# Token layout s = 4p + t in place of s = 128t + p in a three-stage transformer block

### Which function is being tuned?

```python
# x: (32, 512, 256) f32, 16 heads of 16 channels
def ffn(x):            # x_prev: the token before, zeros ahead of the first
    xr = mu_r * x + (1 - mu_r) * x_prev;  xk = mu_k * x + (1 - mu_k) * x_prev
    return sigmoid(xr @ W_r.T) * (square(relu(xk @ W_k.T)) @ W_v.T)
def attn(x):           # sequence of 512 tokens; q, k, v = x @ Wq, x @ Wk, x @ Wv by heads
    energy = einsum('nahd,nbhd->nab', q, k)
    attention = softmax(energy / sqrt(16), axis=2)
    return einsum('nab,nbsd->nasd', attention, v).reshape(N, S, 256) @ Wo + bo
x = x + 0.5 * ffn(layernorm(x))
x = x + attn(layernorm(x))
x = x + 0.5 * ffn(layernorm(x))
```

### What does the change do?

The tokens are laid out as s = 4p + t: partition p holds four neighbouring tokens. A half of x or out is then one piece of 2 KB in each partition, where it was two of 1 KB; the last two stores stay at 1 KB pieces. The transposes write every fourth column of PSUM, so that the turned tile stands in order of the sequence as before. The products that give tokens on partitions need their left side by tiles: the high splits of the mixes and of the heads write, and the low splits read and write, with four elements at a distance of 128 elements (512 bytes) innermost.

```diff
-    x_t = x.rearrange("b (t p) c -> b p t c", p=P)
-    out_t = out.rearrange("b (t p) c -> b p t c", p=P)
+    x_t = x.rearrange("b (p t) c -> b p t c", p=P)
+    out_t = out.rearrange("b (p t) c -> b p t c", p=P)
...
+        def in_order(columns):
+            return columns[:, :, :].rearrange("p n (q t) -> p n q t", t=T) if len(columns.shape) == 3 \
+                else columns.rearrange("p (q t) -> p q t", t=T)
+
+        def by_tile(columns):
+            return columns[:, :, :].rearrange("p n (t q) -> p n q t", t=T) if len(columns.shape) == 3 \
+                else columns.rearrange("p (t q) -> p q t", t=T)
...
-            eng.tensor_tensor(mix_l[s][j][:, :, :], mix[s][j][:, :, :], mix_h[s][j][:, :, :].bitcast(F32),
+            eng.tensor_tensor(by_tile(mix_l[s][j]), in_order(mix[s][j]), by_tile(mix_h[s][j]).bitcast(F32),
                               ALU.subtract).then_inc(mixed_l[j][MIX_LOW_BY[j][q]].sem, 1)
...
-            copy(heads_t_h[:, :, :], heads_t[:, :, :]).then_inc(heads_t_h_made[HEADS_HIGH_BY[b]].sem, 1)
+            copy(by_tile(heads_t_h), in_order(heads_t)).then_inc(heads_t_h_made[HEADS_HIGH_BY[b]].sem, 1)
...
-                    done = pe.transpose(ps[:, c * S + t * P:c * S + (t + 1) * P], z[:, t, c * P:(c + 1) * P], ident)
+                    done = pe.transpose(in_order(ps[:, c * S:(c + 1) * S])[:, :, t], z[:, t, c * P:(c + 1) * P], ident)
...
-                act.activation(mix_h[s][j][:, c, :], mix[s][j][:, c, :], ACT.Copy).then_inc(mixed_h[j].sem, 1)
+                act.activation(by_tile(mix_h[s][j][:, c, :]), in_order(mix[s][j][:, c, :]), ACT.Copy).then_inc(mixed_h[j].sem, 1)
...
-                dve.tensor_tensor(heads_t_l[:, :, :], heads_t[:, :, :], heads_t_h[:, :, :].bitcast(F32),
+                dve.tensor_tensor(by_tile(heads_t_l), in_order(heads_t), by_tile(heads_t_h).bitcast(F32),
                                   ALU.subtract).then_inc(heads_t_l_made.sem, 1)
```

### What does the profiler show before the change?

The page is one execution under the profiler, slowest core; times in us unless marked ns, Lnnn a source line. Parts: engine busy times, 40 slices in busy tenths (PEclk is TensorE's granted clock), DMA queues, the critical chain, the costliest instruction groups (busy, mean ns, idle before and its releaser), DMA issues.

```text
span 151.5 us, 3604 instructions; the slowest of 8 cores (148.7 to 151.5 us)
## 1 busy us (share of the span) xinstructions
PE 141.6 (93%) x1038; PEld 131.8 (87%) x1038; DVE 120.9 (80%) x288; ACT 100.9 (67%) x173; POOL 64.1 (42%) x52
## 2 busy tenths in 40 slices
PE   6956999999999999989999999999999999999990
PEld 6956679799978999978999888999979999989990
DVE  0069999998995879996988989789777799978674
ACT  3017999999894996205993167694576977799520
POOL 1033566584565660973309637800054604700040
PEclk9999999999999999999999999999999999999999
DMA  3999500000000000000000000000000000007015
GB/s 78 200 337 297 191 14 2 0 0 4 0 0 4 2 2 0 2 4 0 0 0 4 0 2 4 0 0 0 4 2 0 2 4 0 0 12 266 2 69 208
DMA packets 5825, 6.52 MB, mean 43 GB/s; under 512 B 560, under 2 KB 4912, under 8 KB 5808
## 3 DMA queue, kind: packets, MB, share of 16 engines
q1 hardware_dynamic: 5248, 5.90, 12.5%
q10 hardware_dynamic: 560, 0.40, 1.3%
HBM read 4.20 MB, written 2.10 MB: 42 GB/s over the span
## 4 chain that ended last, share of the span: by engine, by line
PE 82%; DMA 4%; ACT 4%; DVE 4%; issue 3%; POOL 1%; DVEq 0%; ACTq 0%; POOLq 0%
PE ps_c L327 12%; PE ps_a L327 11%; PE ps_d L341 8%; PE ps_d L397 7%; PE ps_c L335 7%; PE ps_a L335 6%; PE ps_c L312 5%; DMA res<-in_x 4%; PE ps_b L304 4%; PE ps_b L327 4%; PE ps_a L461 3%; PE ps_b L335 3%; PE ps_c L318 2%; PE ps_b L312 2%; PE ps_a L304 2%
## 5 line engine op out<-in xcount | busy, mean ns | idle before, releaser
L845 POOL TENSOR_TENSOR rstd<-var,minus_half 128x4 f32<-128x4 f32 x8 | 8.1, 1010 | 32.3 <-DVE var L686 32.3
L677 DVE BATCH_NORM_STATS2 stats<-res 128x6 f32<-128x256 f32 x32 | 11.4, 410 | 6.5 <-DMA res<-in_x 6.4
L271 POOL TENSOR_TENSOR res<-res,gate 128x512 f32<-128x512 f32 x5 | 7.1, 1423 | 21.2 <-DVE gate L724 21.2
L523 ACT ACTIVATE z_f<-res,shift,rstd 128x256 f32<-128x256 f32 x22 | 11.8, 600 | 2.3 <-POOL shift L847 2.3
L233 POOL TENSOR_TENSOR mix0r_l<-mix0r,mix0r_h 128x1024 fp32r<-128x1024 f32 x4 | 10.0, 2511 | 4.1 <-ACT mix0r_h L559 4.1
L484 PE MATMUL ps_d<-blank 128*128 128x128 f32 x74 | 10.2, 306 | 1.4 <-POOL blank L849 1.4
L397 PE MATMUL ps_d<-z_a 128*128 128x256 f32 (+1 forms) x64 | 11.2, 328 | 0.1
L484 PEld LDWEIGHTS ps_d<-blank 128*128 128x128 f32 x74 | 10.0, 221 | 1.4 <-issue 1.4
L397 PEld LDWEIGHTS ps_d<-z_a 128*128 128x128 f32 x64 | 10.0, 191 | 1.3 <-issue 0.5
L240 DVE TENSOR_TENSOR act_l<-act_k,act_h 128x1024 fp32r<-128x1024 f32 x8 | 9.7, 1216 | 1.5 <-ACT act_k L577 1.5
L263 POOL TENSOR_TENSOR res<-res,bo_all 128x1024 f32<-128x1024 f32 x4 | 9.6, 2388 | 2.9 <-ACT z_a L523 2.9
(11 more groups left out here) (218 smaller groups left out, 504.5 us busy)
## 6 DMA issues: line engine op xcount, KB each, us to landing
res<-in_x SPq DMA_DIRECT2D x7, 256.0 KB, 7.8
out<-res SPq DMA_DIRECT2D x7, 256.0 KB, 2.7
res<-in_x ACTq DMA_DIRECT2D x1, 256.0 KB, 6.7
w_fk<-in_f_wk SPq DMA_DIRECT2D x1, 256.0 KB, 7.5
w_fr<-in_f_wr SPq DMA_DIRECT2D x1, 256.0 KB, 8.5
w_fv<-in_f_wv SPq DMA_DIRECT2D x1, 256.0 KB, 6.9
w_k<-in_wk SPq DMA_DIRECT2D x1, 256.0 KB, 7.4
wq_d<-in_wq SPq DMA_DIRECT2D x1, 256.0 KB, 9.4
```

The lines of the kernel that those rows point to most:

```text
L271: eng.tensor_tensor(stream, stream, gate[q % 2][:, part, :], ALU.add).then_inc(added[ADD_BY[2 * q + h]].sem, 1)
L523: act.activation(z[:, t, :], res[b][:, t, :], ACT.Identity, scale=rstd[n, b][:, t:t + 1], bias=shift[n, b][:, t:t + 1]).then_inc(made.sem, 1)
L677: dve.bn_stats(stats_of[n, b][:, t, :], res[b][:, t, :]).then_inc(stat[n].sem, 1)
L845: pool.tensor_tensor(rstd[n, b][:, :], var[n, b][:, :], minus_half[:, :], ALU.pow).then_inc(rstd_made[n].sem, 1)
```

### How fast was the old version?

| What | Value |
|---|---|
| median of 3 runs | 153.03 us |
| profiled execution: its time / span of its slowest core | 153.11 us / 151.5 us |
| TensorE busy (matmuls) | 141.6 us, 93% |
| VectorE, ScalarE, GpSimd busy | 120.9, 100.9, 64.1 us |
| granted TensorE clock | 9 tenths or more of full speed in every slice |
| share of TensorE in the chain that ended last | 82% |
| DMA packets; of them 1 KB pieces of x and out | 5825; 4096 |
| store of 256 KB / of 128 KB (last two), issue to landing | 2.7 us / 1.8 us |
| ScalarE high split of a mix, 128x512, mean of one | 619 to 639 ns |
| VectorE low split, 128x1024, mean of one | 1216 to 1299 ns |

### What was expected?

TensorE was taken to set the time from about 20 us on, and before that the first load, statistics and first splits. Sum: 153.0 - 0.5 + 1.6 + 0.5 + 0.4 = 155.0 us, range 152.2 to 160.5.

### Faster or slower?

Run time went up by 9.7%.

The changed kernel takes 167.85 us (median of 4 runs, 167.21 to 168.07) against 152.99 us for the kernel before, measured beside it (median of 4). The ratio is 1.0968, with a 95% interval of 1.0941 to 1.0994. The profiled execution has a span of 166.5 us on its slowest core. The granted TensorE clock was 0.995 to 0.999 on its eight cores (the higher of the two levels, 2.4 GHz) and 0.997 to 1.000 before, so the clock is no part of the loss.

A forecast was written before the change was run, and what follows sets the result against it.

The forecast's parts named there:

- The side: Whole kernel: slower by over 0.3% with chance 0.60, within 0.3% 0.14, faster 0.26.
- The mechanism: TensorE reads its instructions in order, so a late split adds to the end once its slack is used up.
- The high splits on ScalarE: Filling stage: ScalarE's 32 splits, with VectorE's other splits, may lose a little, 0.4 us in all.
- that remainder: The 0.4 us put on ScalarE's 32 and VectorE's other splits in the filling stage.
- The low splits: GpSimd's splits: 1.2 us more each, between nothing and a doubling; two without slack add 1.0 + 0.6 = 1.6 us.
- The cast of the heads on VectorE: Strided, 0.5 us more each; one ahead of the last attention's output product counts, 0.5 us.
- Slack: Two GpSimd splits, ending at 22.75 and 32.27 us, have no slack; later ones have 1 to 10 us to spare.
- The transfers: First load of x: larger pieces save 0.5 us of its 6.43 us in the chain; other loads are off the path.
- The transposes: TensorE's 96 transposes, 10.4 us in all: halved rate would give about 164 us, held for less likely.

### Why was the prediction wrong: the price of a step in the splits?

The forecast was 155.0 us with a range of 152.2 to 160.5; measured were 167.85. The side was right (slower) and the size was not: +2.0 us foretold, +14.9 us measured. The mechanism was right too, that a split which comes late delays the products of TensorE, which works in order; the prices of the splits, and which of them count, were not.

**The main cause** is that every split (a copy that rounds a tile to its high part, or a subtraction that leaves the low rest), whose operands in SBUF now step 512 bytes between elements, takes longer, and that splits stand close ahead of the products. With all splits put back to contiguous access, and the new transfers and transposes kept, the kernel took 153.05 us beside 153.16 for the one before (ratio 0.9972, 0.9933 to 1.0011). Each part costs on its own: with only the low splits stepped the kernel took 159.23 us (ratio 1.039), with only the high splits stepped 161.52 (1.0533).

**The high splits on ScalarE: the step that failed.** The prediction lumped ScalarE's 32 high splits and most of VectorE's splits into "may lose a little in the filling stage", 0.4 us, with no row behind it. One 128x512 high split went from 631 to 1145 ns. The 32 of them kept ScalarE busy for 34.4 us instead of 19.4, and ScalarE feeds TensorE in a fixed order; the stepped high splits alone cost about 8 us. In the filling stage alone GpSimd's first low split began 2.4 us late, mostly for this. A price was put only on GpSimd's splits and on one VectorE cast.

**The low splits.** For VectorE's nine low splits no price was named beyond that remainder; they went from 1.22 to 2.0 us each. For GpSimd's the estimate was 1.2 us each, and it was too high: medians went from 2.41 to 2.58 us up to 2.95 to 3.02, about 0.5 us. All low splits together, stepped alone, cost about 6 us, where the sum had 1.6 for GpSimd's. In a bench kernel that walked each split another way, GpSimd took 2418 ns with only the write stepped and 2932 with only one read stepped, so it pays for a read and not for the write. The Trainium skill ("GPSIMD Engine Reference", section "Performance pitfalls for Q7 kernels") puts a read with a byte step above 8 at about half as much time again; the edge agrees (2430 ns at 8 bytes, 2908 and 2947 at 16), while the price here was 22% (2932 over 2411). VectorE's longer splits also held GpSimd up: a GpSimd subtraction on 128x4 elements that took 0.20 us before took 1.69, and ended 0.07 us after the VectorE split beside it.

**The cast of the heads on VectorE.** It was foretold to lose its pace and take 0.5 us more; it went from 688 to 1220 ns, as said. But its neighbours weren't priced: the low split after it took another 0.8 us, and the high split on ScalarE, which takes the place of the cast in two of the four sequences, 1.0 us. All of these stand in the chain ahead of the attention's output products.

**Slack.** It was said that two GpSimd splits have no slack and that the others have 1 to 10 us to spare. That weighed the slack of each split against its own delay only. A late split moves TensorE, which moves the results that ScalarE and VectorE wait for, and their own queues are longer too. This account is argued from the two chains; what they show is that the products for the Gram matrix came 4.0 us late in sequence 0 and 8.8 us late in sequence 3, and the last value products 14.8 us late, while TensorE's share of the chain fell from 82% to 53%.

**The transfers.** Half a microsecond was expected from larger pieces in the first load. It stood in the chain for 6.43 us in the one trace before and 6.51 in the changed kernel, but for 5.50 to 6.18 in four more traces with the same transfers (6.18 with all splits contiguous, 5.50 with contiguous highs, 5.55 with contiguous lows, 5.82 with the splits walked tile by tile). With one trace before, a gain of that size is neither shown nor excluded, and the time with all splits contiguous allows it too. There are fewer packets on the main queue (3456 instead of 5248), but each takes longer: 12.5% of 16 engines over 151.5 us is 303 us or 58 ns a packet, and 11.5% over 166.5 us is 306 us or 89 ns a packet. The queue spent about as much engine time on the same bytes in larger pieces.

**The transposes.** The long side of the range came from TensorE writing every fourth PSUM column; at half the rate the time was to be about 164 us, above the range's own end (added to the sum of 155.0, its 10.4 us give 165.4). It cost nothing: 274 ns for a 128x128 transpose before, 278 in the changed kernel, and 274 with the splits put back. The Trainium skill ("SBUF — State Buffer", section "Door 1: The DMA port swizzle") says that non-contiguous access to PSUM significantly slows matmuls; for these fp32 transposes the measurement says otherwise, and it decides. The same passage of the Trainium skill tells of 16-byte lines in SBUF and of a penalty for each access that crosses to a new one. On ScalarE, steps of 16 to 512 bytes costing alike, and pieces of 16 bytes in any order costing nothing (622 ns), agree with that. GpSimd's stepped writes, which cost nothing (2418 ns), do not, and neither does the passage's statement that four fp32 can be strided for free, as a step of 16 bytes took 1146 ns and one of 8 bytes 656 to 718.

### What carries over to other kernels?

A change of layout that makes the transfers neat can cost more elsewhere than it brings, and the place to look is every elementwise instruction whose innermost step in SBUF becomes 16 bytes or more: here steps of 16 to 512 bytes made an fp32 instruction on ScalarE or VectorE 1.6 to 1.9 times as long, whichever operand stepped and in whichever order it was walked. Price all instructions that the new access touches, each engine by itself, before looking at the slack, and treat the slack of an in-order pipeline as shared: the cost of the stepped highs alone (about 8 us) and of the stepped lows alone (about 6) added up almost to that of both (14.9). Where a reordering is needed, in this kernel the PSUM side took it for nothing: the transposes write every fourth column at full pace. Whether the splits could leave the reordering to a PSUM access in this kernel was not tried.

### What did the runs show of the hardware that was not expected?

- A 128x512 fp32 copy from SBUF to SBUF on ScalarE takes 0.61 to 0.64 us contiguous, 0.66 to 0.72 at a step of 8 bytes, and 1.08 to 1.16 at 16, 64 or 512 bytes, for a stepped read and a stepped write alike. Reading PSUM at a step of 64 bytes and writing SBUF contiguously took it 0.59.
- A 128x1024 subtraction on VectorE takes 1.22 us contiguous or at 8 bytes (1226 and 1221 ns) and 2.0 us when one operand steps 16 or 512 bytes; with the write and one read both stepped, or both reads, it is 2.0 us still.
- The same on GpSimd takes 2.42 us with a stepped write and 2.93 with one stepped read, against 2.41 contiguous. With both reads stepped the only one took 4.53, in a trace where contiguous ones reached 3.54.
- A GpSimd subtraction of 128x4 elements that begins while VectorE subtracts two SBUF tiles ended 0.05 to 0.07 us after VectorE did, four times in two traces, and so took 0.60 to 1.69 us instead of 0.20.
- TensorE writes a transposed tile to every fourth fp32 column of PSUM in the time of a contiguous one, 274 ns.
